# A decoder layer with eight experts: the early routing is cut into finer parts between the attention steps

### What does this kernel compute?

```python
x = _layernorm(x + _attn(x, x, x, ..., True), ln1_g, ln1_b)               # causal self-attention
x = _layernorm(x + _attn(x, encoder_output, encoder_output, ..., False), ln2_g, ln2_b)
x = _layernorm(x + _moe(x, router_w, router_b, e_w1, e_b1, e_w2, e_b2), ln3_g, ln3_b)

def _moe(x, rw, rb, w1, b1, w2, b2):
    router_weights = jax.nn.softmax(xf @ rw + rb, axis=-1)
    topw, topi = jax.lax.top_k(router_weights, K)
    topw = jax.nn.softmax(topw, axis=-1)
    combine = jnp.zeros((T, E), xf.dtype).at[jnp.arange(T)[:, None], topi].add(topw)
    h = jax.nn.gelu(jnp.einsum('td,edf->etf', xf, w1) + b1[:, None, :], approximate=False)
    eo = jnp.einsum('etf,efd->etd', h, w2) + b2[:, None, :]
    out = jnp.einsum('etd,te->td', eo, combine)
```

### What does the change do?

`choose_best` and `choose_second` are each cut in two, and `places` gives its first half to a new `tile_starts`. In the first router the parts stand at different steps of VectorE, so that attention's work comes between them. Its 12 scatters, two tiles to a slot in slots 50 to 55, stand at 12 named steps in slots 50 to 56. In the second router the counts matmul moves from (59, 2) to (61, 0), the starts and places from (60, 0) to (61, 1) and (61, 2), and the scatters from slots 60 to 63 to slots 62 to 65. Nothing that is computed changes.

```diff
-    def choose_best(self):
+    def choose_best(self, part):
...
+        if part == 1:
+            link(v.tensor_tensor(w8["equal"][:], w8["prob"][:], rep(w1["best"][:]), ALU.is_equal))
...
-    def choose_second(self):
+    def choose_second(self, part):
...
-    def places(self, counts):
+    def tile_starts(self, counts):
...
         v.tensor_tensor(counts[:], ahead[now][:, n - 1], totals[:, n - 1], ALU.add).then_inc(self.sems["counts_read"], 1)
-        link(v.tensor_tensor(w8["pos"][:], w8["within"][:], ahead[now][:], ALU.add))
+        self.starts = ahead[now]
+
+    def places(self):
+
+        v, w8, link = self.nc.vector, self.w8, self.link
+        link(v.tensor_tensor(w8["pos"][:], w8["within"][:], self.starts[:], ALU.add))
...
+    SCATTER_AT = ((50, 0), (50, 1), (50, 3), (51, 1), (52, 1), (52, 3), (53, 1), (54, 1), (54, 3), (55, 1), (56, 1), (56, 3))
...
-            if (n, u) == (59, 2):
+            if (n, u) == (61, 0):
                 claim(0)
                 r2.counts()
...
-            if (n, u) == (46, 1):
-                r1.choose_best()
-            if (n, u) == (47, 1):
-                r1.choose_second()
+            if (n, u) in ((46, 1), (46, 2)):
+                r1.choose_best(u - 1)
+            if (n, u) in ((47, 1), (47, 2)):
+                r1.choose_second(u - 1)
             if (n, u) == (49, 1):
-                r1.places(counts_first)
+                r1.tile_starts(counts_first)
+            if (n, u) == (49, 2):
+                r1.places()
+            if (n, u) == (49, 3):
                 r1.weigh()
...
-            if (n, u) == (58, 3):
-                r2.choose_best()
-            if (n, u) == (59, 1):
-                r2.choose_second()
-            if (n, u) == (60, 0):
+            if (n, u) in ((58, 3), (59, 0)):
+                r2.choose_best(n - 58)
+            if (n, u) in ((59, 1), (59, 3)):
+                r2.choose_second(u // 2)
+            if (n, u) == (61, 1):
                 r1.await_(dve, "scattered", 16 * TOPK * FIRST_TILES)
-                r2.places(counts_early)
+                r2.tile_starts(counts_early)
+            if (n, u) == (61, 2):
+                r2.places()
                 r2.weigh()
...
-            if 50 <= n < 50 + FIRST_TILES // 2 and u in (1, 3):
-                first_router.scatter([2 * (n - 50) + u // 2])
+            if (n, u) in SCATTER_AT:
+                first_router.scatter([SCATTER_AT.index((n, u))])
...
-            if 60 <= n < 64 and u in (1, 3):
-                second_router.scatter([2 * (n - 60) + u // 2])
+            if 62 <= n < 66 and u in (1, 3):
+                second_router.scatter([2 * (n - 62) + u // 2])
```

More of the change, by code:

```diff
@@ L228, in shift_logits @@
         v.tensor_tensor(w8["shifted_logit"][:], w8["logit"][:], self.rep(w1["top"][:]), ALU.subtract).then_inc(self.sems["shift_done"], 1)
-    def choose_best(self):
+    def choose_best(self, part):
         v, w8, w1, link, rep = self.nc.vector, self.w8, self.w1, self.link, self.rep
+        if part == 1:
+            link(v.tensor_tensor(w8["equal"][:], w8["prob"][:], rep(w1["best"][:]), ALU.is_equal))
+            link(v.tensor_tensor(w8["sel"][:], w8["equal"][:], self.rows(self.tables["first_weight"][:]), ALU.mult))
+            link(v.tensor_reduce(w1["first"][:], w8["sel"][:], AX.X, ALU.max))
+            return link(v.tensor_tensor(w8["one_a"][:], w8["sel"][:], rep(w1["first"][:]), ALU.is_equal))
         self.await_(v, "exped", 1)
@@ L237, in choose_best @@
         link(v.tensor_reduce(w1["best"][:], w8["prob"][:], AX.X, ALU.max))
[L238 to L241, removed]
-    def choose_second(self):
-        v, w8, w1, link, rep = self.nc.vector, self.w8, self.w1, self.link, self.rep
[L246 to L249, removed]
+    def choose_second(self, part):
+        v, w8, w1, link, rep = self.nc.vector, self.w8, self.w1, self.link, self.rep
+        if part == 0:
+            link(v.scalar_tensor_tensor(w8["prob_b"][:], w8["one_a"][:], -2.0, w8["prob"][:], ALU.mult, ALU.add))
+            link(v.tensor_reduce(w1["best_b"][:], w8["prob_b"][:], AX.X, ALU.max))
+            link(v.tensor_tensor(w8["equal"][:], w8["prob_b"][:], rep(w1["best_b"][:]), ALU.is_equal))
+            return link(v.tensor_tensor(w8["sel"][:], w8["equal"][:], self.rows(self.tables["first_weight"][:]), ALU.mult))
         link(v.tensor_reduce(w1["first_b"][:], w8["sel"][:], AX.X, ALU.max))
@@ L437, in attention @@
     x2_done = sem("x2_done")
+    SCATTER_AT = ((50, 0), (50, 1), (50, 3), (51, 1), (52, 1), (52, 3), (53, 1), (54, 1), (54, 3), (55, 1), (56, 1), (56, 3))
+    assert len(SCATTER_AT) == FIRST_TILES
     block = ctx.enter_context(nc.Block())
@@ L1562, in body @@
                     if j == 0:
-                        router.places(count_all)
+                        router.tile_starts(count_all)
+                        router.places()
                         router.weigh()
@@ L1572, in _ @@
             router.shift_logits()
-            router.choose_best()
-            router.choose_second()
+            router.choose_best(0)
+            router.choose_best(1)
+            router.choose_second(0)
+            router.choose_second(1)
             first_turns(dve, body)
```

### What does the profiler show before the change?

The page is one execution under the profiler, slowest core; times in us unless marked ns, Lnnn a source line. Parts: engine busy times, 40 slices in busy tenths (PEclk is TensorE's granted clock), DMA queues, the critical chain, the costliest instruction groups (busy, mean ns, idle before and its releaser), DMA issues. The chain is left out here.

```text
span 691.5 us, 17739 instructions
## 1 busy us (share of the span) xinstructions
PE 561.1 (81%) x6064; PEld 402.1 (58%) x6065; DVE 373.2 (54%) x1071; ACT 368.2 (53%) x819; POOL 373.3 (54%) x520
## 2 busy tenths in 40 slices
PE   3699897899988988898886887738893999999590
PEld 1245554555655656556554665527892999999340
DVE  7746465667765766665873647314621334433183
ACT  2117475777776776676765555434750444444042
POOL 4117576775447365463458722760476177765274
PEclk8559899999998998999888665855996999999895
DMA  5976754869786889675762700104488455553442
GB/s 131 250 182 105 162 97 119 170 145 194 115 202 118 148 214 209 145 114 135 143 110 82 173 11 3 49 15 113 124 174 136 114 153 159 154 150 112 151 161 76
DMA packets 128165, 91.95 MB, mean 133 GB/s; under 512 B 26360, under 2 KB 117752, under 8 KB 128088
## 3 DMA queue, kind: packets, MB, share of 16 engines
q1 hardware_dynamic: 123544, 81.56, 53.5%
q0 software_dynamic: 4544, 9.38, 4.5%
HBM read 52.14 MB, written 38.24 MB: 131 GB/s over the span
## 5 line engine op out<-in xcount | busy, mean ns | idle before, releaser
L947 DVE TENSOR_REDUCE row_max<-bank 128x4 f32<-128x512 f32 (+1 forms) x256 | 168.4, 669 | 142.1 <-PE bank L657 139.2
L832 ACT ACTIVATE probs<-bank 128x512 f32<-128x512 f32 (+1 forms) x256 | 149.5, 596 | 80.7 <-PE bank L664 78.2
L1125 POOL TENSOR_SCALAR_AFFINE_SELECT probs<-probs 128x512 f32<-128x512 f32 x128 | 80.2, 635 | 70.1 <-ACT probs L832 69.7
L657 PE MATMUL bank<-k_pack,q_pack 48*128 48x128 bf16 (+1 forms) x1024 | 107.0, 233 | 11.7 <-ACT probs L832 5.4
L657 PEld LDWEIGHTS bank<-k_pack,q_pack 48*128 48x128 bf16 x1024 | 63.6, 101 | 81.9 <-issue 58.2
L664 PE MATMUL bank<-q_pack,k_pack 50*128 50x128 bf16 (+1 forms) x1024 | 107.9, 237 | 0.4 <-ACT probs L832 0.4
L1467 ACT ACTIVATE hidden<-bank,b_all 128x256 f32<-128x256 f32 x156 | 64.8, 472 | 77.6 <-PE bank L1404 77.0
L1414 PEld LDWEIGHTS bank<-w_all,hidden 128*128 128x128 f32 x624 | 76.3, 193 | 4.7 <-issue 2.7
L1414 PE MATMUL bank<-w_all,hidden 128*128 x624 | 76.7, 277 | 1.9 <-DVE count_all L272 1.8
L1404 PE MATMUL bank<-x_t,w 128*128 128x256 f32 x312 | 76.8, 391 | 0.1
L1629 POOL DMA_INDIRECT result_dram<-result,where x54 | 51.9, 960 | 42.5 <-DVE result L1536 31.2
(11 more groups left out here) (274 smaller groups left out, 966.0 us busy)
## 6 DMA issues: line engine op xcount, KB each, us to landing
q_pack<-q_dram SPq DMA_DIRECT2D x64, 192.0 KB, 5.4
w<-in_L_xattn_e_w SPq DMA_DIRECT2D x39, 256.0 KB, 2.6
q_dram<-q_parts SPq DMA_DIRECT2D x16, 384.0 KB, 3.3
k_pack<-k_dram SPq DMA_DIRECT2D x32, 192.0 KB, 4.6
k_pack<-k_dram SPq DMA_DIRECT2D x32, 180.0 KB, 4.1
q_dram<-q_parts SPq DMA_DIRECT2D x16, 256.0 KB, 3.4
f_y<-result_dram SPq DMA_DIRECT2D x16, 256.0 KB, 6.0
x_rows<-rows_dram SPq DMA_DIRECT2D x27, 130.0 KB
```

What stands on the lines that cost most here:

```text
L657: mm = nc.tensor.matmul(bank[:, i * keys_n:(i + 1) * keys_n], q_pack[r0:r0 + ROWS, r_n, a, j_n * SQ:(j_n + 1) * SQ], k_pack[r0:r0 + ROWS, ...
L832: nc.scalar.activation(probs[0:keys, n % 2, 4 * u:4 * u + 4].rearrange("p h q -> p (h q)"), t_bank[u % 2][0:keys, :], ACT.Exp, scale=SCORE ...
L947: v.tensor_reduce(row_max[:, h % 2, j, NAT_SIDE[u], 4 * (u // 2):4 * (u // 2) + 4], n_bank[u % 2][:, 0:4 * keys].rearrange("p (h k) -> p h ...
L1125: gp.affine_select(out=p, in_=p, compare_op=ALU.is_ge, fill=0.0, base=0, pattern=[[0, 4], [1, SQ]], channel_multiplier=-1).then_inc(select ...
```

### How long did it take before?

| | us |
|---|---|
| median of 3 runs | 700.01 |
| lowest, highest | 688.75, 702.2 |
| the profiled execution, and its span | 693.32, 691.5 |
| PE busy in the span | 561.1 (81%) |
| POOL busy in the span | 373.3 (54%) |
| DVE busy in the span | 373.2 (54%) |
| ACT busy in the span | 368.2 (53%) |
| attention's last instruction on GpSimd ends | 466.25 |
| the expert part's first matmul begins | 469.89 |

### Did it help?

The edit cost 0.93% of the run time.

The change made the kernel 0.93% slower by the ratio of the timed runs, 1.0093 with a 95% interval of 1.0062 to 1.0125, which is 4.3 to 8.7 us. The medians of all 20 runs of each kernel are 701.83 us and 696.57 us, 5.3 us apart. The ratio is the larger figure because it leaves out runs over 1.5% above the fastest of their kernel, and these are seven of the kernel before and none of the changed kernel; by the means of all 20 runs the ratio is 1.006. The profiled execution of the changed kernel has a span of 702.4 us.

A forecast was written before the change was run, and what follows sets the result against it. The prediction took GpSimd, attention's last engine, to bound the start of the expert part. 3.5 us off and 4.2 us on made about 1 us slower, no change against 700.01: 700 us, with 690 to 708 held 8 times in 10.

The forecast's parts named there:

- a gain of 3.5 us: Slots 50 to 56: 3 us off PE's waits for GpSimd's split, plus 0 to 1 us from the first router's cuts.
- a loss of 4.2 us: Attention's tail: second router's scatters start one slot later, near 439, so attention ends at 470.4, 4.2 us later.
- GpSimd sets the end of attention: End of attention: the expert part starts only when GpSimd is through, so a microsecond there moves the end by one.
- PE's gain of 3.67 us is hidden: Tail: PE's 3.67 us stall ahead of the residual goes, but GpSimd's later end hides the gain.
- The strongest way to a slower time: After the last gain: scatter data still landing and later block turns at the lower clock, another 7 us, to 708 us.

### Why the prediction of no change was wrong

The main cause of the 0.93% is that the second router's places on VectorE moved from slot 60 to slot 61. GpSimd's 16 row scatters can't start before them, and GpSimd is the engine that ends attention. With the second router's part of the change alone the kernel took 1.0080 of the time before (1.0041 to 1.0119). With that part, but these places one slot earlier, it took 0.9988 (0.9951 to 1.0024), and with the whole change and these places one slot earlier 0.9973 (0.9925 to 1.0021). The later steps of the scatters in GpSimd's list are not free either: put alone into the kernel before, they cost 0.60% (0.24% to 0.96%), since GpSimd then stands 4.71 us for moments that VectorE has not finished. With the places moved behind the residual in slot 60 this wait is 1.61 us, and no loss shows.

Distances below are taken from a slot's mark, the start of VectorE's normalisation of a unit's heads, which comes once in every slot. The prediction added a gain of 3.5 us and a loss of 4.2 us to about 1 us slower; measured were 4.3 to 8.7 us slower.

**That GpSimd sets the end of attention: right.** In every one of the seven kernels the expert part's routing on GpSimd begins 3.6 us behind GpSimd's last gain. In the changed kernel PE was through at 461.33 us and VectorE at 462.20, and the gain ended at 476.00. In the kernel before, though, GpSimd's last deviation waited 2.71 us for VectorE's moments, so there a microsecond of GpSimd's work counted in full only once this wait was used up, as the sum had it.

**That the tail loses 4.2 us: right in mechanism and in size, the size in part by luck.** The prediction took GpSimd's 34.15 us of work, took away the idle 2.71, and started it later; the changed kernel needed 31.46 us without a gap, where 31.4 was said. The end moved by 4.08 us, counted from slot 57, the last mark ahead of the second router's work (63.87 us against 59.79); from slot 60 it is 3.25 us. The difference, 0.8 us, lies between the marks of slots 58 and 60, 14.78 us against 13.95, where the second router's choices are cut in parts. So the first scatter came 5.94 us later by slot 60's mark and 6.77 by slot 57's; the prediction had put it 6.9 us later, with no term for the stretch between. The 1.76 us for which GpSimd waits for ScalarE ahead of the last gain were not among its idle time, but they are in every kernel and cancel.

The Trainium skill, "DMA: Bandwidth & Descriptors", section "SWDGE vs HWDGE vs iDMA", says that for a DMA issued from GpSimd a core of GpSimd itself computes the descriptors. The trace agrees with it: each scatter holds GpSimd for 0.96 us and comes 1.26 us behind the last one, and the deviation that everyone waits for stands behind them.

**That PE's gain of 3.67 us is hidden: right.** The stall went (slots 60 to 61 took 6.96 us in place of 11.21), PE and VectorE were through, and then PE stood idle for 18.32 us instead of 10.92. With the places in slot 60, but behind the residual, a part of it comes out: the end lies 1.9 us earlier by slot 60's mark than in the kernel before and 1.1 us by slot 57's, too little to show in the ratios.

**That slots 50 to 56 and the first router's cuts give 3.5 us back: wrong, and this is the step that failed.** It was read from one wait: PE waited 7.3 us for GpSimd's split of the row maxima. That wait did fall, to 1.6 us. But the new order also puts three tiles' scatters ahead of the deviation of slot 51, instead of two, and the first of them waits 1.01 us for VectorE. With the first router's part alone that deviation began 10.36 us behind slot 50's mark (369.26 less 358.90) instead of 7.63 (359.16 less 351.53, first router as before). ScalarE waited 7.34 us for it in place of 1.51, and PE 6.9 us for ScalarE in place of 1.4. The work of an engine that goes through its list in order was moved from before one waited-for instruction to before another. From slot 50 to slot 57 it took 52.59 to 52.70 us in the three kernels with the new order and 52.03 to 53.50 in the four with the old one. With the first router's part alone the kernel took 0.9992 of the time before (0.9959 to 1.0025), which lies between a gain of 2.8 us and a loss of 1.7. So the term of 3.5 us was about nothing, and the loss of the tail stood without it.

**What the sum left out.** The expert part took 1.15 us longer in the changed kernel (226.40 us from the last gain to the end of the span, against 225.25) and 1.31 us longer with the second router's part alone. In both, the granted clock between 10 and 20 us behind the last gain was 0.63 and 0.62, against 0.76 before, and the first down matmul began 24.50 and 24.61 us behind the last gain in place of 23.64. The other five kernels' expert parts took 222.81 to 225.25 us. PE's longer stand ahead of the expert part does not explain it by itself: with only the scatters' steps moved PE stood 18.28 us, the clock there was 0.75, and the first down matmul began after 23.63 us, as before. Whether something else in the later end brings it about or it is chance in two kernels isn't settled. With it, 4.08 and 1.15 make 5.23 us, inside the measured 4.3 to 8.7; the end of attention alone is a little under that range.

**The strongest way to a slower time** was named as late data of the scatters and a lower clock, for 7 us more. The data cost nothing: PE began the expert part 3.64 us behind the last gain, before and after. The expert part took 1.15 us longer in all, so at most that much of the 7 us showed. The slower time came without the rest, from a tail as predicted and a gain that wasn't there.

### What carries over to other kernels?

When a stage ends on an engine that has a fixed list, write the end as a sum: when its first piece can start, plus the work, plus the gaps that are left. A producer that moves one slot later moves the end, less the idle time still in the list, even if it takes a stall off the busiest engine. And when background work is moved off one instruction that others wait for, look for the next such instruction in the same list: a wait that shrinks in the profile is no gain until the distance between two marks around it has shrunk too.

### What did the runs show of the hardware that was not expected?

In a single slot the granted clock can make a difference between two profiles that is not far below what this change made in the whole kernel. The stretch from slot 45 to slot 46, with the same instructions in it, took 7.77 us at a granted clock of 0.95 and 7.76 us in one kernel, but 11.01 us at 0.54 in another, 3.24 us more (the two levels are 2.4 and 1.2 GHz, so the one stretch ran nearly all at the upper and the other nearly all at the lower). With only the scatters' steps moved it took 9.43 us at 0.74, and in the three kernels left 10.82 to 10.98 us at 0.54 to 0.55.

A small VectorE operation can take nearly eight times as long beside a GpSimd operation. The timelines of VectorE and GpSimd, kernel after:

```profile
430.98 1.23 DVE L255 TENSOR_TENSOR first_gap<-first_best_b,first_best 128x8 f32<-128x8 f32 x1
```

```profile
430.91 1.27 POOL L1187 TENSOR_TENSOR x_all<-x_all,ln_g_rows_cross 128x512 f32<-128x512 f32 x1
```

The subtraction of 8 columns took 1.23 us and ended as GpSimd's multiplication did; in the kernel before, the same instruction took 0.16 us while GpSimd was idle. The Trainium skill, "SBUF — State Buffer", section "SBUF: two separate sides", says that a VectorE operation with two SBUF inputs and a GpSimd operation that reads SBUF hold one pair of ports by turns, each for its whole length; these two rows agree with it.
